# A four-layer cross-attention kernel: rotary sums on VectorE, fp32 keys and values, and a part of layer 2's keys and values moved ahead

## The chip, the cores and the metric

One Trainium2 chip with all 8 of its cores. Each core computes two of the sixteen batches and never talks to another. The metric is the device time of the slowest core, in microseconds (us). The kernel is written in direct instructions: every engine (TensorE for matmuls, VectorE, ScalarE, GpSimd, and SyncE for DMA) has its own stream of instructions, and they wait for each other through semaphores alone.

## The reference, cut to what matters

```python
x = x + tanh(g_xattn[0]) * L0_xattn(layernorm(x), ctx)      # 32 heads of 128, 4 KV heads, keys from [ctx, latents]
x = x + tanh(g_ffn[0])   * L0_ffn(layernorm(x))             # int8-like quantised gate/up/down, 512 -> 256 -> 512
x = x + tanh(g_xattn[1]) * L1_xattn(layernorm(x), ctx, pos, mask)   # 32 heads of 128, 8 KV heads, rotary, masked
x = x + tanh(g_ffn[1])   * L1_ffn(layernorm(x))             # base product + 8 routed low-rank experts
x = x + tanh(g_xattn[2]) * L2_xattn(layernorm(x), ctx)      # 16 heads of 96, 4 KV heads, keys from [ctx, latents]
x = x + tanh(g_ffn[2])   * L2_ffn(layernorm(x))             # base product + top-2 of 8 low-rank experts
x = x + tanh(g_xattn[3]) * L3_autocorrelation(layernorm(x), ctx)
x = x + tanh(g_ffn[3])   * L3_ffn(layernorm(x))             # gated, 512 -> 1376 -> 512
# layer 1's rotary step, on queries and keys:
q = q * cos[pos] + rotate_half(q) * sin[pos]
```

x and ctx are (16, 64, 512) in fp32. A core holds 2 x 64 = 128 token rows of x and as many of ctx, one row per partition, so nearly every product is a 128-row product.

## The kernel before, in words

**Tiling.** The weights come as tiles of up to 128 x 2048 fp32 (1 MB), one DMA each, through 7 raw slots (`RAW_SLOTS`), in the order of first use. A wide product is done in three passes of fp32r matmuls (L592, `three`): a weight tile is split into a high half (ScalarE copies it to fp32r, step HI, L994; the copy itself is at L992) and a low half (VectorE subtracts, step LO, L1182, subtraction at L1186), each in two instructions of 1024 columns, into one of 4 split slots; then high x high, low x high and high x low are summed in a PSUM bank by 12 matmuls (L607). A raw slot is loaded again when VectorE has done its low halves (L558).

**Attention.** Layers 0 and 1 run over 8 groups of 4 heads, layer 2 over 4 groups. A group has the steps QUERIES (three-pass product, L694), in layer 1 QROPE (rotary, VectorE L1260 to L1271 makes the two products; their sum is done by GpSimd at L1533, for the groups in `SUMMED_BY_DVE` by VectorE at L1289), QTURN (4 transposes, L714), SCORES (8 matmuls, L735; in layer 1 the mask comes first, L728), softmax on VectorE (L1308, L1317), ScalarE (L1061) and GpSimd (SCALE, L1549), PTURN (4 transposes of the probabilities, L744), PV (L756), a split of its result (ScalarE L992, VectorE L1324), and WO (three-pass product into the bank "o"). In layer 1 the probabilities of the two batches lie in a block-diagonal form that GpSimd clears first (BLANK, L1522).

**Keys and values.** KEYS (L658) and VALUES (L684). Layers 0 and 2 take them from context and latents side by side (`hid`, filled by ScalarE in SPREAD, L1008); layer 2 makes all of them after its layer norm, since the latents are needed: 24 matmuls for VALUES and 48 for KEYS. Layer 1 takes them from the context alone: four tiles, each a three-pass product, done in the stretch between layer 0's attention and layer 1's (two of them inside the tail of layer 0's attention).

**Order.** It is written out by hand as strings of words (L297 to L323) that `plan` turns into one list; each engine runs its own steps of this list in that order. `QUERIES:1:0` is the step of layer 1, group 0; `hi` and `lo` stand for the next half split that is due on ScalarE and VectorE; in BODY the letters are q QUERIES, r QROPE, t QTURN, s SCORES, n SCALE, w PTURN, v PV, o WO, each with a fixed distance to the running group. `WARM:p:12:0` is 12 matmuls of the identity whose result nobody reads. FEED0, FEED1, FEED2, MIX and FEED3 are the stretches between and after the attentions. Each of the 8 PSUM banks has a chain of users (`banks`, L179): a step that writes a bank waits until the reader named for the step before has done.

The wait of a step on a bank, as the list gives it (L184 and after):

```python
    if kind == "PTURN":
        return me("p", "act", "out")
    if kind == "PV":
        return me("v", "dve", "lo")
```

The three passes (L598 to L601), as `rhs_lo` turns them round:

```python
                passes = [(0, 0, None), (0, 1, rhs_lo), (1, 0, lhs_lo)]
                if rhs_lo is not None:
                    passes = [passes[0], passes[2], passes[1]]
```

and PV of layer 1 (L754 to L757), two full-height matmuls:

```python
                for b in range(BC):
                    v0 = kv * P if lay == 1 else b * G * hd + kv * hd
                    mm = pe.matmul(bank["v"][0:hd, b * n:(b + 1) * n], V[:, v0:v0 + hd], PT[:, b * n:(b + 1) * n],
```

An fp32 matmul of the program shows in the trace as two matmul instructions, an fp32r one and a transpose as one.

## Time and profile before

| | |
|---|---|
| median of 3 runs | 328.15 us (328.15 to 328.48) |
| the profiled execution | 327.74 us, slowest core's span 325.7 us (all cores 324.7 to 325.7) |
| TensorE busy | 291.7 us (90%), 1600 matmuls |
| VectorE busy | 258.0 us (79%) |
| ScalarE busy | 203.3 us (62%) |
| GpSimd busy | 40.1 us (12%) |
| from HBM | 67.54 MB, 208 GB/s over the span |
| chain that ended last | TensorE 53%, VectorE 24%, ScalarE 12%, issue 5%, DMA 4% |

All times inside the kernel are counted from the span's start on the slowest core of one profiled execution. A matmul's end is modelled and takes in the depth of the array, so a row of 12 matmuls reads about 0.2 us longer than the array was held; the pitch from one group's start to the next one's is the better measure. Attention of layer 0 runs to about 102 us, of layer 1 from 124 to 198, of layer 2 from 219 to 263; layer 3 follows.

### The profile page before, as it was taken

The page shows a single profiled execution, that of the slowest core. Times are in us where ns is not written, and L with a number is a line of the kernel's source. Part 1 is how long each engine was busy: PE and PEld are TensorE (multiplying, and loading weights), DVE is VectorE, ACT ScalarE, POOL GpSimd, SP SyncE. Part 2 cuts the span into 40 slices and gives each one's busy share as a digit, 9 for nine tenths or more (in the row PEclk, how much of TensorE's full clock was granted, in tenths as well). Part 3 has the DMA queues.
Part 4 walks back from the last instruction along what each step waited for, and adds up shares of the span by engine and source line. Part 5 has one row for each costly group of instructions (what it writes and reads, how often), then busy time and mean ns, then how long its engine had stood idle before and what let it go on. Part 6 is the DMA issues. An engine that isn't in the chain of part 4 may idle for free.

```text
span 325.7 us, 4662 instructions; the slowest of 8 cores (324.7 to 325.7 us)
## 1 busy us (share of the span) xinstructions
PE 291.7 (90%) x1600; PEld 241.1 (74%) x1600; DVE 258.0 (79%) x451; ACT 203.3 (62%) x412; POOL 40.1 (12%) x37
## 2 busy tenths in 40 slices
PE   1689999999999988899999989999989989489995
PEld 0478888878788875787888868789988658347883
DVE  3578658988798898999999779684688478788992
ACT  2688678689785274566988975345687752143760
POOL 0000111111300111233333200000021310000000
PEclk9999999999999995999999999999999999969999
DMA  6999999998689641979988535634455652120000
GB/s 184 321 333 334 351 334 341 344 334 291 199 261 293 229 131 55 260 238 291 343 301 298 200 100 193 251 139 164 163 176 210 234 203 59 72 97 1 2 0 32
DMA packets 11111, 68.10 MB, mean 209 GB/s; under 512 B 1360, under 2 KB 1744, under 8 KB 4048
## 3 DMA queue, kind: packets, MB, share of 16 engines
q1 hardware_dynamic: 11088, 67.81, 62.6%
q8 instruction: 13, 0.21, 0.3%
q14 instruction: 10, 0.08, 0.1%
HBM read 67.54 MB, written 0.26 MB: 208 GB/s over the span
## 4 chain that ended last, share of the span: by engine, by line
PE 53%; DVE 24%; ACT 12%; issue 5%; DMA 4%; POOL 1%; SPq 1%; ACTq 0%; DVEq 0%; POOLq 0%
PE bank_q L607 17%; PE bank_o L607 14%; DVE split L1186 10%; PE bank_s L607 6%; ACT prob L1061 5%; ACT split L992 4%; DMA raw<-in_weights 4%; PE bank_v L756 3%; PE bank_s L735 2%; PE bank_p L624 2%; DVE bias L1308 2%; PE bank_v L624 2%; DVE rotary L1269 1%; DVE OT L1324 1%; PE bank_p L744 1%
## 5 line engine op out<-in xcount | busy, mean ns | idle before, releaser
L1186 DVE TENSOR_TENSOR split<-raw,split 128x1024 fp32r<-128x1024 f32 (+3 forms) x130 | 149.2, 1178 | 17.4 <-ACT split L992 17.0
L992 ACT ACTIVATE split<-raw 128x1024 fp32r<-128x1024 f32 (+3 forms) x130 | 123.2, 1001 | 19.7 <-PE bank_o L607 8.7
L607 PE MATMUL bank_q<-split,zT 128*128 128x512 f32 (+2 forms) x312 | 80.7, 409 | 2.6 <-ACT zT L992 1.4
L607 PEld LDWEIGHTS bank_q<-split,zT 128*128 128x128 f32 x312 | 59.1, 198 | 16.9 <-ACT zT L992 2.2
L607 PE MATMUL bank_o<-split,OT 128*128 128x512 f32 (+1 forms) x240 | 60.8, 403 | 0.8 <-ACT OT L992 0.8
L607 PEld LDWEIGHTS bank_o<-split,OT 128*128 128x128 f32 (+1 forms) x240 | 44.0, 189 | 10.8 <-issue 1.4
L1061 ACT ACTIVATE prob<-bank_s,bias 128x128 f32<-128x128 f32 (+1 forms) x80 | 26.6, 345 | 22.9 <-DVE bias L1308 22.5
L1549 POOL TENSOR_TENSOR prob<-prob,sinv 128x512 f32<-128x512 f32 (+1 forms) x20 | 18.3, 914 | 171.1 <-DVE sinv L1317 171.1
L1533 POOL TENSOR_TENSOR qn<-rotary 128x512 f32<-128x512 f32 x9 | 16.9, 1883 | 46.4 <-DVE rotary L1271 45.7
L756 PE MATMUL bank_v<-PT,V 128*128 128x256 f32 (+1 forms) x80 | 20.7, 381 | 1.4 <-DVE OT L1324 1.4
L735 PE MATMUL bank_s<-KT,QT 128*128 128x128 f32 (+2 forms) x160 | 20.8, 273 | 0.3 <-DVE QT L1299 0.3
L735 PEld LDWEIGHTS bank_s<-KT,QT 128*128 128x128 f32 (+1 forms) x160 | 19.7, 192 | 1.0 <-DVE QT L1299 0.7
L1324 DVE TENSOR_TENSOR OT<-bank_v,OT 128x512 fp32r<-128x512 f32 (+1 forms) x20 | 13.7, 687 | 8.0 <-ACT OT L992 7.9
L756 PEld LDWEIGHTS bank_v<-PT,V 128*128 128x128 f32 (+1 forms) x80 | 13.6, 185 | 3.6 <-ACT PT L992 1.8
L1061 ACT ACTIVATION_READ_ACCUMULATOR prob<-bank_s,bias 128x1 f32 x80 | 16.3, 204 | 0.0
L992 ACT ACTIVATE OT<-bank_v 128x512 fp32r<-128x512 f32 (+1 forms) x20 | 12.0, 602 | 4.4 <-PE bank_v L756 4.4
L992 ACT ACTIVATE zT<-bank_t 128x256 fp32r<-128x256 f32 x12 | 3.9, 380 | 17.0 <-PE bank_t L636 17.0
L744 PE MATMUL bank_p<-ident_sb,prob 128*128 128x128 f32 x80 | 12.3, 277 | 2.3 <-POOL prob L1549 2.3
L624 PEld LDWEIGHTS bank_v<-ident_sb 128*128 128x128 f32 x116 | 13.5, 192 | 0.7 <-issue 0.4
L744 PEld LDWEIGHTS bank_p<-ident_sb,prob 128*128 128x128 f32 x80 | 9.4, 142 | 6.0 <-POOL prob L1549 4.6
L624 PE MATMUL bank_v<-ident_sb 128*128 128x128 f32 x116 | 13.7, 276 | 0.0
L714 PE MATMUL bank_t<-ident_sb,qn 128*128 128x128 f32 (+1 forms) x80 | 12.2, 274 | 1.2 <-POOL qn L1533 1.2
(213 smaller groups left out, 357.6 us busy)
## 6 DMA issues: line engine op xcount, KB each, us to landing
raw<-in_weights SPq DMA_DIRECT2D x54, 1024.0 KB, 8.7
raw<-in_weights SPq DMA_DIRECT2D x7, 768.0 KB, 5.0
inv<-in_ffn SPq DMA_DIRECT2D x1, 1152.0 KB, 23.4
four<-in_fourier SPq DMA_DIRECT2D x1, 896.0 KB, 10.3
rope_sb<-in_rope SPq DMA_DIRECT2D x1, 512.0 KB, 21.7
raw<-in_weights SPq DMA_DIRECT2D x1, 512.0 KB, 4.6
raw<-in_weights SPq DMA_DIRECT2D x1, 384.0 KB, 4.1
route_sb<-in_route SPq DMA_DIRECT2D x1, 324.0 KB, 7.7
```

The costliest lines, as they stand in the source:

```text
L607: mm = pe.matmul(out, lhs[i][a], rhs[i][b], start=first and i == a == b == 0, stop=last and i == len(lhs) - 1 and (a, b) == passes[2][:2])
L624: pe.matmul(bank[name][:, 0:P], ident[:, :], ident[:, :], start=True, stop=True)
L714: mm = pe.transpose(bank["t"][0:hd, c * P:(c + 1) * P], qn[g % 2][:, c * hd:(c + 1) * hd], ident[:, :])
L735: mm = pe.matmul(bank[o][:, t * n:(t + 1) * n], QT[g % 2][0:hd, t * P:(t + 1) * P], KT[0:hd, k0:k0 + n], start=lay != 1, stop=lay != 1 or ...
L744: mm = pe.transpose(bank["p"][:, t * P:(t + 1) * P], prob[g % 2][:, t * P:(t + 1) * P], ident[:, :])
L756: mm = pe.matmul(bank["v"][0:hd, b * n:(b + 1) * n], V[:, v0:v0 + hd], PT[:, b * n:(b + 1) * n], start=True, stop=True)
L992: act.activation(dst, src, ACT.Copy, **scaled).then_inc(act_done, one(step, event))
L1061: ins = act.activation(dst, bank["s%d" % (g % 2)][:, t * n:(t + 1) * n], ACT.Exp, bias=bias[:, c:c + 1], scale=-1.0, accum_out=ssum[:, c:c ...
L1186: dve.tensor_tensor(w[:, 1, half(i, h)], raw[i % RAW_SLOTS][:, half(i, h)], f(w[:, 0, half(i, h)]), ALU.subtract).then_inc(dve_done, one(s ...
L1324: dve.tensor_tensor(lo, bank["v"][0:hd, :].rearrange("p (b g q) -> p b g q", b=BC, g=G), f(hi), ALU.subtract).then_inc(dve_done, one(step, ...
L1533: pool.tensor_tensor(dst[:, :], turned[0][:, :], turned[1][:, :], ALU.add).then_inc(pool_done, one(step, "out"))
L1549: pool.tensor_tensor(pr, pr, inv, ALU.mult).then_inc(pool_done, one(step, "p"))
```

## The change

What it does, in the order of the diff. VectorE sums the rotary products of groups 0, 2, 4 and 6 of layer 1 (before: of group 0). Six weight tiles (layer 1's four key and value tiles, and the two second low-rank tiles `up1` and `up2`) are no longer split: their products run in one pass of fp32 matmuls straight from the raw slot, which is loaded again once the product is made. The context is loaded a second time with its two batches exchanged (`swap`), and transposed next to the latents, so that SPREAD goes. ScalarE's copies of keys and values take several instructions each. Layer 1's probabilities are no longer block-diagonal (BLANK goes): PTURN has 2 transposes, PV has 4 matmuls on halves of 64 rows, and its result lies half in bank "p" and half in bank "v". Layer 2's keys are made token by token and transposed (KTURN2), and the products of its context keys and context values move into FEED1. x is put into bank "o" by an identity matmul ahead of layer 0 (JOIN0), the gate goes into layer 0's values, and layer 0's second norm reads that bank. The order of all words is another, one BODY for each round, with other counts in WARM. FEED2, MIX and FEED3 keep their steps with `hi` and `lo` placed otherwise.

```diff
-SUMMED_BY_DVE = (0,)
+SUMMED_BY_DVE = (0, 2, 4, 6)
...
+UNSPLIT = {("k", 1, 0), ("k", 1, 1), ("up1",), ("up2",), ("v", 1, 0), ("v", 1, 1)}
...
     if kind == "PV":
-        return me("v", "dve", "lo")
+        return {o: ("dve", step, "lo") for o in ("vp" if step[1] == 1 else "v")}
...
-START = """LN:a0 TURN:a0 hi hi GATES SPREAD:a0 lo lo TURN:ctx hi lo SPREAD:ctx hi hi"""
-HEAD = ("""hi lo QUERIES:0:0 VALUES:0:0 hi lo lo hi VALUES:0:1 lo hi hi KEYS:0:0 hi lo lo hi lo lo lo KEYS:0:1 hi
-    QTURN:0:0""",
-        """hi BLANK QUERIES:1:0 hi lo lo QROPE:0 hi lo lo QUERIES:1:1 QROPE:1 QTURN:1:0""",
-        """lo SPREAD:a2 QUERIES:2:0 VALUES:2:0 hi VALUES:2:1 lo hi lo hi hi lo lo KEYS:2:0 KEYS:2:1 hi hi QTURN:2:0 lo""")
-BODY = ("""lo hi lo q w lo s o t n v hi hi hi x hi lo""",
-        """hi q lo w s lo n r lo o t v hi hi lo hi""",
-        """q lo w hi s lo n t o v hi""")
-TAIL = ("""lo QUERIES:0:7 lo hi SCORES:0:6 ROPE lo SCALE:0:6 lo PTURN:0:5 WO:0:4 hi QTURN:0:7 PV:0:5 SCORES:0:7
-    PTURN:0:6 hi hi lo SCALE:0:7 lo WO:0:5 lo hi lo hi PV:0:6 lo PTURN:0:7 KEYS:1:0 hi hi WO:0:6 hi hi lo lo lo
-    PV:0:7 lo VALUES:1:0 WO:0:7 hi lo""",
-        """PTURN:1:5 SCORES:1:6 QTURN:1:7 hi WO:1:4 lo lo SCALE:1:6 PV:1:5 hi SCORES:1:7 PTURN:1:6 hi lo WO:1:5
-    SCALE:1:7 PV:1:6 lo lo PTURN:1:7 PV:1:7 hi hi lo lo WO:1:6 WO:1:7 hi lo hi hi""",
-        """lo QUERIES:2:3 hi SCORES:2:2 lo SCALE:2:2 PTURN:2:1 QTURN:2:3 hi lo WO:2:0 hi PV:2:1 lo PTURN:2:2 SCORES:2:3
-    hi SCALE:2:3 PV:2:2 lo WO:2:1 hi PTURN:2:3 lo WO:2:2 hi lo hi PV:2:3 WO:2:3 hi hi hi lo lo""")
-BESIDE = """- - MASK HOT - -"""
-FEED0 = """OUT:0 hi hi KEYS:1:1 lo LN:f0 QUANT0 hi WARM:p:12:0 VALUES:1:1 QTURN0:0 QTURN0:1 KROPE:0 lo GATE0 lo QUANT0I
-    WARM:p:20:1 hi hi hi QTURN0:2 lo hi KTURN:0 KROPE:1 hi hi DOWN0 KTURN:1 hi LN:a1 TURN:a1"""
-FEED1 = """hi OUT:1 LN:f1 lo WARM:v:16:3 TURN:f1 MEAN1 lo lo LORA1 ROUTE1 hi SCORE1 COEF1 lo hi BASE1 HTURN1 lo BASE1LO
-    hi hi lo UP1 ADD1 LN:a2 hi WARM:v:17:4 hi lo TURN:a2 lo"""
+START = """JOIN0 LN:a0 TURN:a0 hi lo hi TURN:swap hi hi"""
+HEAD = ("""GATES lo hi hi hi lo VALUES:0:0 QUERIES:0:0 lo VALUES:0:1 hi lo lo lo hi KEYS:0:0 lo hi hi lo QTURN:0:0 hi
+    KEYS:0:1 hi lo lo hi""",
+        """hi lo QUERIES:1:0 hi lo hi lo QROPE:0 QUERIES:1:1 hi lo lo QROPE:1 hi QTURN:1:0""",
+        """QUERIES:2:0 KEYS:2:1 hi hi lo lo VALUES:2:0 hi hi QTURN:2:0 lo hi hi lo lo lo KTURN2:1""")
+BODY = ("""w lo lo q s t hi hi n o v x / lo lo q w hi s lo t n hi lo o v x / q hi lo w hi s lo t n o hi lo hi lo v x /
+    q w hi s lo t n v o x hi hi lo lo hi lo / q w hi hi s n t lo lo o hi lo hi lo v x / q w hi s t lo n hi o lo
+    v hi x lo""",
+        """q hi hi w lo s lo lo n r v t o / lo q hi w s lo n r hi v lo t o / q w hi hi s lo lo n v t o hi r lo / hi lo
+    q w hi hi s lo lo n t v o r hi / q w hi lo s hi hi n r v t o lo lo hi hi / q w hi hi lo s r n v t o hi""",
+        """q hi s w o lo n hi t v / lo q w s t o n hi hi lo lo v""")
+TAIL = ("""hi ROPE SCORES:0:6 QUERIES:0:7 hi hi PTURN:0:5 lo lo TURN:ctx lo SCALE:0:6 WO:0:4 QTURN:0:7 hi PV:0:5
+    SCORES:0:7 PTURN:0:6 WO:0:5 lo SCALE:0:7 hi PV:0:6 lo PTURN:0:7 hi hi lo lo PV:0:7 WO:0:6 WO:0:7 hi lo""",
+        """lo SCORES:1:6 QTURN:1:7 PTURN:1:5 hi WO:1:4 lo SCALE:1:6 lo PV:1:5 hi hi SCORES:1:7 lo lo PTURN:1:6 WO:1:5
+    SCALE:1:7 lo PV:1:6 hi PTURN:1:7 lo lo PV:1:7 lo hi WO:1:6 lo hi hi WO:1:7 lo""",
+        """QUERIES:2:3 hi hi PTURN:2:1 SCORES:2:2 lo QTURN:2:3 SCALE:2:2 WO:2:0 PV:2:1 hi hi PTURN:2:2 SCORES:2:3 lo
+    SCALE:2:3 lo lo PV:2:2 WO:2:1 hi hi lo lo PTURN:2:3 WO:2:2 hi PV:2:3 hi lo WO:2:3 lo""")
+BESIDE = """- - HOT MASK - -"""
+FEED0 = """hi lo LN:f0 OUT:0 VALUES:1:0 QUANT0 KEYS:1:0 WARM:p:1:0 KROPE:0 QTURN0:0 QTURN0:1 hi hi GATE0 KEYS:1:1 hi hi
+    QUANT0I lo lo WARM:p:1:1 QTURN0:2 lo VALUES:1:1 KROPE:1 DOWN0 KTURN:0 LN:a1 hi KTURN:1 TURN:a1"""
+FEED1 = """lo WARM:v:17:3 OUT:1 LN:f1 hi lo hi TURN:f1 lo MEAN1 LORA1 ROUTE1 SCORE1 BASE1 COEF1 hi lo HTURN1 hi lo
+    BASE1LO hi hi lo UP1 lo KEYS:2:0 VALUES:2:1 WARM:v:1:4 ADD1 LN:a2 TURN:a2 KTURN2:0"""
...
+            def tile_whole(name):
+
+                i = tile_at[name]
+                pe.wait_ge(tile_in[i % RAW_SLOTS], 16 * (i // RAW_SLOTS + 1))
+                return raw[i % RAW_SLOTS]
+
+            def one_pass(out, lhs, rhs, first=True, last=True):
+
+                for i in range(len(lhs)):
+                    mm = pe.matmul(out, lhs[i], rhs[i], start=first and i == 0, stop=last and i == len(lhs) - 1)
+                return mm
 
...
+            def of_tokens(out, context, w, w_lo, n):
+
+                waits = {}
+                if context:
+                    pe.wait_ge(dve_done, at("dve", ("TURN", "swap"), "lo"))
+                else:
+                    waits = transposed(("a", 2))
+                return three(out, [[(swapped_of if context else latent_of)[:, a, k] for a in range(2)] for k in range(KC)],
+                             [[w[:, a, k * n:(k + 1) * n] for a in range(2)] for k in range(KC)], **waits, rhs_lo=w_lo)
+
+            def keys_turn2(step):
+                h, hd = step[1], HD[2]
+                pe.wait_ge(act_done, at("act", ("KEYS", 2, h), "out"))
+                bank_free(step, "p")
+                for c in range(G):
+                    mm = pe.transpose(bank["p"][0:hd, c * P:(c + 1) * P], turned[h][:, c * hd:(c + 1) * hd], ident[:, :])
+                mm.then_inc(pe_done, one(step, "turned"))
 
...
+                    w = tile_whole(name)
+                    bank_free(step, o)
+                    one_pass(bank[o][:, :], [ctxTv[:, k, :] for k in range(KC)], [w[:, k * n:(k + 1) * n] for k in range(KC)]
+                             ).then_inc(pe_done, one(step, "made"))
+                    return
+                w, w_lo = tile_hi(name)
+                bank_free(step, o)
+                if lay == 2:
+                    of_tokens(bank[o][:, 0:n], h == 0, w, w_lo, n).then_inc(pe_done, one(step, "made"))
...
+                if lay == 1:
+
+                    bank_free(step, "p")
+                    for b in range(BC):
+                        for j in range(2):
+                            own, v0 = slice(j * S, (j + 1) * S), (b * 8 + kv) * P
+                            out = outputs(1)[:, 2 * j:2 * j + 2, b, :]
+                            mm = pe.matmul(out, V[own, v0:v0 + hd], PT[own, b * P:(b + 1) * P], start=True, stop=True)
+                    mm.then_inc(pe_done, one(step, "made"))
+                    return
...
+                to, of = (t[0:HD[lay], c:c + BANK].rearrange("p (i c t) -> p i c t", i=2, c=2 * BC)
+                          for t, c in ((KT, h * BANK), (bank["q%d" % h], 0)))
+                act.activation(to[:, :, 0:4:3, :], of[:, :, 0:2, :], ACT.Copy)
+                act.activation(to[:, :, 1, :], of[:, :, 3, :], ACT.Copy)
+                copy(to[:, :, 2, :], of[:, :, 2, :], step, "out")
...
+                if lay:
+                    act.wait_ge(pe_done, at("pe", ("PV", lay - 1, GROUPS[lay - 1] - 1), "made"))
+                if lay == 1:
+                    for b in range(BC):
+                        for j in range(2):
+                            ins = act.activation(V[j * S:(j + 1) * S, (b * 2 + h) * n:(b * 2 + h + 1) * n], bank["s%d" % h][b * S:(b + 1) * S, 0:n], ACT.Copy)
+                    ins.then_inc(act_done, one(step, "out"))
+                else:
+
+                    if lay == 0:
+                        act.wait_ge(act_done, at("act", ("GATES",), "gates"))
+                    by = lambda rows: dict(scale=tg[rows, 0:1]) if lay == 0 else {}
...
-            def spread(step):
...
+            def out(step):
+                if step[1] == 0:
+                    act.wait_ge(dve_done, at("dve", ("LN", ("f", 0)), "z"))
+                    copy(x[:, :], bank["o"][:, :], step, "x")
...
+                elif tag == ("f", 0):
+                    dve.wait_ge(pe_done, at("pe", ("WO", 0, GROUPS[0] - 1), "made"))
...
+                rows = bank["o"] if tag == ("f", 0) else x
...
-            def blank(step):
...
```

## Rows read from the trace of the kernel before

**Rows 1.** Busy time by stage; columns: stretch, us, each engine busy, clock, DMA.

```profile
89.00:101.00 12.00, 12.00 (x55) 9.70 (x54) 10.58 (x11) 10.05 (x14) 0.09 (x1) 1.00 0.90 261
137.00:181.00 44.00, 42.33 (x239) 35.83 (x239) 42.15 (x58) 33.91 (x83) 16.82 (x13) 1.00 0.87 283
```

**Rows 2.** The chain that ended last: start us, us, engine, tile, line, count.

```profile
15.57 0.95 ACT hid L1015
...
102.17 2.80 PE bank_q L607 x12
...
114.09 4.46 PE bank_p L624 x40
...
122.50 0.60 ACT KT L992
```

**Rows 3.** Groups of instructions, shapes kept apart: busy us, mean ns, idle before.

```profile
L1186 DVE TENSOR_TENSOR split<-raw,split 128x1024 fp32r<-128x1024 f32 x108 | 132.3, 1256 | 12.7 <-ACT split L992 12.4
...
L992 ACT ACTIVATE split<-raw 128x1024 fp32r<-128x1024 f32 x108 | 108.6, 1059 | 12.5 <-PE bank_o L607 5.0 <-PE bank_q L607 4.7 <-DMA raw<-in_weights 2.8
```

**Rows 4.** Timeline of VectorE, end of layer 0's attention.

```profile
102.21 0.75 DVE L1180 SCALAR_TENSOR_TENSOR x_sb<-bank_o,tanh_gates,x_sb 128x512 f32<-128x512 f32 x1
...
102.89 1.22 DVE L1186 TENSOR_TENSOR split<-raw,split 128x1024 fp32r<-128x1024 f32 x1
...
104.03 0.69 DVE L1202 BATCH_NORM_STATS2 ln<-x_sb 128x6 f32<-128x512 f32 x1
```

**Rows 5.** Timeline of TensorE, layer 0's feed-forward block.

```profile
110.47 0.66 PE L777 MATMUL bank_p<-ident_sb,q 128*128 128x128 f32 x4
...
119.38 1.17 PE L786 MATMUL bank_o<-split,qT 128*128 128x512 f32 x4 [0.17 <-ACT qT L1087]
...
124.42 8.79 PE L607 MATMUL bank_q<-split,zT 128*128 128x512 f32 x24 [0.47 <-ACT zT L992]
```

**Rows 6.** Granted clock (the column of 0.83 here) ahead of layer 1's queries.

```profile
123.00:124.00 1.00, 0.71 (x4) 0.42 (x4) 0.93 (x4) 1.00 (x3) 0.68 (x1) 0.83 0.00 0
```

**Rows 7.** Timeline of TensorE, layer 1's attention.

```profile
160.90 1.03 PE L756 MATMUL bank_v<-PT,V 128*128 128x256 f32 x4
...
164.56 0.60 PE L744 MATMUL bank_p<-ident_sb,prob 128*128 128x128 f32 x4
...
172.92 0.60 PE L744 MATMUL bank_p<-ident_sb,prob 128*128 128x128 f32 x4
...
191.31 1.10 PE L756 MATMUL bank_v<-PT,V 128*128 128x256 f32 x4 [1.07 <-DVE OT L1324]
```

**Rows 8.** Timeline of TensorE, products on halves of the rows, layer 2.

```profile
265.40 0.69 PE L893 MATMUL bank_p<-ctx_sb,four 64*128 64x512 f32 x1
265.41 0.69 PE L893 MATMUL bank_v<-ctx_sb,four 64*128 64x512 f32 x1
...
266.46 1.13 PE L885 MATMUL bank_s<-ctx_sb,four 128*128 128x512 f32 x2
```

**Rows 9.** Timeline of VectorE, layer 1's attention.

```profile
131.70 0.69 DVE L1289 TENSOR_TENSOR qn<-rotary 128x512 f32<-128x512 f32 x1
...
140.60 4.57 DVE L1186 TENSOR_TENSOR split<-raw,split 128x1024 fp32r<-128x1024 f32 x3
...
163.82 0.68 DVE L1324 TENSOR_TENSOR OT<-bank_v,OT 128x512 fp32r<-128x512 f32 x1
```

**Rows 10.** Timeline of GpSimd, layer 1's attention.

```profile
140.82 2.13 POOL L1533 TENSOR_TENSOR qn<-rotary 128x512 f32<-128x512 f32 x1 [0.73 <-DVE rotary L1271]
```

**Rows 11.** Timeline of TensorE, head of layer 2's attention.

```profile
219.28 2.67 PE L607 MATMUL bank_q<-split,zT 128*128 128x384 f32 x12 [0.47 <-ACT zT L992]
221.79 4.40 PE L607 MATMUL bank_s<-split,hid 128*128 128x384 f32 x24
226.03 5.80 PE L607 MATMUL bank_q<-hid,split 128*96 128x256 f32 x48
...
234.81 1.05 PE L735 MATMUL bank_s<-KT,QT 96*128 96x128 f32 x8
```

359 lines of the change are left out of this document (213 added, 146 removed).

## The prediction

> **What bounds the kernel now.** I read the busy times by stage first. In the tail of layer 0's attention TensorE is busy 12.00 of 12.00 us, in the body of layer 1's attention 42.33 of 44.00, and VectorE there 42.15 [rows 1]. So inside the attentions work taken off TensorE is time, and VectorE has little to spare in layer 1. Between the attentions it is otherwise: the chain of waits runs through norm, quantiser and small products, one after the other, and TensorE fills its time with WARM. The 40 instructions of one WARM last 4.46 us, 0.1115 us for 128 columns of fp32 [rows 2]. That gives the price of fp32: 512 columns are 4 x 0.1115 = 0.446 us an instruction, two instructions a matmul, so a tile of 4 matmuls is 3.5 us (8 x 0.446 = 3.57, a little less since the fixed part does not grow). Three passes of fp32r take 2.80 us (the row at 102.17, [rows 2]). The fp32 tile is thus 0.7 us dearer on TensorE. What it spares is elsewhere: two halves of 1.06 us on ScalarE and two of 1.26 us on VectorE per tile [rows 3].
>
> **The change part by part** (minus is a gain).
>
> Start. SPREAD's copy of 0.95 us on the chain [rows 2] goes; in its place the copies of keys and values become several. ScalarE still waits for tiles from HBM here. Between -0.95 and 0 I take -0.5. JOIN0's matmul runs while the norm and the first tile are under way. KEYS' three copies ahead of the bank that group 1's queries need cost +0.3 against one of 0.60 (bound: 0 to +0.6).
>
> Layer 0's tail. Two of layer 1's key and value products (2 x 2.80) leave a stage in which TensorE is full: -5.6. The context's four transposes come in, 4 x 0.11 = +0.45. The products had also covered the time between the last PTURN and the last PV, in which ScalarE copies the probabilities; in layer 1, where nothing covers it, TensorE waits 1.07 us there [rows 7]: +1.0. Sum -4.15.
>
> Layer 0's feed-forward stretch. Now it runs from the end of WO at 102.17 to layer 1's queries at 124.42, 22.25 us [rows 2, 5]. VectorE no longer adds x (0.75) and no longer has a split (1.22) ahead of the norm's statistics at 104.03 [rows 4], which saves 1.8 on its side. But TensorE now has all four fp32 products here, and their order sets the time: two of them, 7.0; quantised rows' transposes and gate as now, 114.09 - 110.47 = 3.6 [rows 2, 5]; a third, 3.5; two WARM of one matmul, the inner transposes, 0.7; the fourth, 3.5. So DOWN0 starts 18.3 us after WO instead of 119.38 - 102.17 = 17.2: +1.1. From DOWN0 to the queries, 5.04 us now [rows 5], the fourth product's four copies, two key copies of 0.60 [rows 2] and a split are queued on ScalarE ahead of the copy of the norm's transposes; GpSimd's clearing beside the norm goes. I take +0.1 (bound -0.4 to +1.0). Sum +1.2.
>
> Clock. The 24 matmuls of the first two queries take 8.79 us [rows 5] where 24 take 5.6 at the full clock. In the microsecond before them the mean grant is 0.83 [rows 6]: it fell from 2.4 to 1.2 GHz within it, some 4.5 us after DOWN0 began, with only two groups of transposes between. In the new order the fourth product runs right up to DOWN0, so the thin stretch is shortened to about 4 us. I take it that the clock holds. Of the 3.2 us only some 2.0 are gained, since the second pass must wait for VectorE's low half of the transposes: -2.0 (bound -3.2 to 0).
>
> Layer 1's attention. A round lasts 172.92 - 164.56 = 8.36 us [rows 7], TensorE's work without a gap. PTURN loses two of four transposes, -0.22. PV is now 4 instructions of 256 columns, 4 x 0.22 = 0.89; it becomes four pairs of 128 columns on the two halves of the rows. Such halves run side by side: the two of 265.40 and 265.41 start together, and the two pairs take 266.46 - 265.40 = 1.06 us [rows 8] where 2 x 0.446 = 0.89 would do and 1.78 would be one after the other. So PV becomes 4 x 0.1115 + 0.17 = 0.62, and 0.05 more for its front: -0.22 (bound -0.44 to 0). Over 8 groups 8 x 0.42 = -3.4. The Trainium skill, TensorEngine Tiling (Array Packing), section Tiling Modes, says that changing the tiling mode drains TensorE; that speaks against halves in the midst of full-height work, twice in each group. By that rule the 0.17 would be paid at the front as well, PV would gain 0.1, and layer 1 would give 8 x 0.32 = -2.6 in place of -3.4; the trace shows the 0.17 for pairs and way back together, and no more.
>
> PV and PTURN now share bank "p", so a PTURN waits until VectorE has made the low half of the PV before it. In the body a transpose group, WO and queries, 6 us, lie between. In the tail they don't: PTURN 6 and 7 come 1.0 and 0 us after a PV whose two halves take about 1.6 us in their queues, +0.6 and +1.2 after the copies that get shorter. +1.8. Layer 1: -1.6.
>
> The three further sums on VectorE cost 0.69 each [rows 9]. GpSimd's sum slows VectorE's splits beside it: three take 4.57 [rows 9] while it runs for 2.13 [rows 10], against 3 x 1.22 [rows 4] = 3.66 without. So a moved sum costs 0.69 and gives about 0.9 back or less; and 16 of the words `lo` stand in the six rounds where 24 stood. Nothing on the path: 0 (bound -1 to +1.5).
>
> Layer 1's feed-forward stretch. `up1` in fp32: +0.7 on the chain (its low half of the activations was covered). The two moved products of layer 2, 2 x 2.1 us (half of the 24 matmuls that start at 221.79 and end at 226.03 [rows 11]), stand where WARM was, beside the sum and the norm, and are 0.65 longer than these with the copies behind them: +0.65. WARM 17 for 16: +0.1. Sum +1.4.
>
> Layer 2's head. From the first queries to the first scores it is 234.81 - 219.28 = 15.5 us [rows 11]. Keys were 48 matmuls, 5.80 us by their row, values 4.40. Now three products of 2.1 (first queries, latents' keys, latents' values), two groups of transposes (0.9), second queries 2.1, and 0.3 for the low half: 9.5 us. The copies into the keys lie beside the second queries. -6.0. DMA has room; the two tiles are wanted 5 us earlier, and each raw slot of a fp32 tile is held until its product, which I cost at nothing since seven slots cover some 20 us; without that cover a tile of 1 MB would add its 3 us.
>
> Layer 2's groups and all behind: `up2` and another order, 0 (bound -1 to +1).
>
> Sum: -0.5 + 0.3 - 4.15 + 1.2 - 2.0 - 1.6 + 1.4 - 6.0 = -11.35. The profiled execution took 327.74 us (span 325.7 and 2.0 around it), 0.41 under the median of 328.15. So 316.4 on its own scale and 316.8 beside the median.
>
> **The rivals.**
> - The clock falls again before layer 1. For it: DOWN0, transposes and waits still fill 4 us, and ScalarE's queue may make it 5. Then its 2.0 are not gained: 318.8 us.
> - The halves and the shared bank cost nothing. For it: the two products of [rows 8] start within 0.01 us. Then PV gives 0.44, the tails lose nothing: -1.8 more in PV and -1.8 in the stalls: 313.2 us.
> - Layer 2's moved work lands on the chain: its splits come late in the norm's stretch, so that the 4.2 us are added there and not hidden. Against it: six fewer halves are due before. 316.8 + 4.2 = 321.0 us.
> - The drain rule at both ends of PV: 0.8 us less gain, 317.6 us; it lies so near that I count it with the forecast.
> - Slower than before: the shared bank binds in the body too. Seven PTURNs wait for VectorE. Now PV starts at 160.90 and its low half is done at 163.82 + 0.68 = 164.50 [rows 7, 9], 3.6 us later, and the next PTURN comes about 6 us after a PV. To eat 11.35 us and 0.7 more, each of the seven must wait 1.7 us, so the low half must come 7.7 us after PV: VectorE, with three sums more, must lag by 4 us more than now. Then 329 us or above. Against it: fewer splits in the rounds.
>
> **How the numbers follow.** Forecast 0.45, clock falls 0.30, halves free 0.12, layer 2's work on the chain 0.09, slower 0.04. The range takes in the second to fourth with the bounds: from 316.8 down by 6.5 (3.6 for halves and stalls, 1.2 more of clock, the rest from start, VectorE and layer 2) to 310.3, up by 5.2 (2.0 clock, 0.9 copies, 1.5 VectorE, 0.8 drain) to 322.0. Faster by over 0.2% (0.65 us, about what a measurement of this kernel can tell from no change) 0.95, within it 0.01, slower 0.04.
>
> **What would show it.** Right: the four fp32 products of 3.5 us between WO and layer 1's queries, that stretch still 22 to 24 us long; a round in layer 1 of about 7.9 us in place of 8.36; pairs of 64-row matmuls with equal starts; layer 2's head at 9.5 us; waits of PTURN on VectorE in layer 1's tail and not in its body; the grant at 1.00 through layer 1's first queries. Wrong: a fp32 tile well above 3.5 us, rounds still at 8.4, or layer 1's norm and layer 2's products one after the other.

## The result, and the profile after

The changed kernel took 339.22 us (median of four executions, 338.4 to 339.96), the kernel before 328.31 beside it: a ratio of 1.0348, with 1.0318 to 1.0378 as its 95% interval. **Slower by 3.5%**, where the prediction had 316.8 us and a chance of 0.95 for faster. The profiled execution took 339.39 us. The number can't be understood without one thing that the clock column shows: in each of these four executions one or two pairs of cores worked at a granted clock of 0.81 (read from the trace in the profiled execution, from a mean clock of 0.89 and longer spans in the others), and in three of the four of the kernel before none did.

The view by core (span, mean granted clock) of the changed kernel:

```profile
core 0: 337.2 us, clock 0.885
core 1: 336.2 us, clock 0.890
core 2: 320.9 us, clock 0.992
core 3: 322.8 us, clock 0.984
core 4: 337.6 us, clock 0.888
core 5: 336.2 us, clock 0.889
core 6: 324.8 us, clock 0.972
core 7: 324.2 us, clock 0.972
```

Cores 0, 1, 4 and 5 are on average 13.6 us behind the other four, which do the same work. Before, all eight lay between 324.7 and 325.7. Busy time by stretch on core 4 (columns as in [rows 1]; the first number behind the engines is the granted clock):

```profile
128.00:131.00 3.00, 3.00 (x14) 2.40 (x14) 2.97 (x6) 2.01 (x2) 0.00 (x0) 1.00 0.97 300
140.00:180.00 40.00, 39.83 (x214) 33.93 (x213) 31.98 (x48) 28.40 (x71) 6.88 (x8) 0.81 0.75 260
250.00:290.00 40.00, 38.39 (x174) 29.38 (x172) 27.31 (x59) 24.85 (x53) 6.22 (x5) 0.81 0.39 137
```

At 128 us the core is at 2.4 GHz; from layer 1's third queries (131 us) into layer 3 (294 us) it has 0.81 of that, which is neither of the two levels (1.2 and 2.4 GHz). So the prediction's steps are read on core 2, where it is 1.00 in all of these stretches. Its layer 1 by the same view, against the second row of [rows 1]: VectorE's busy time fell by 5 us, TensorE is as full as before (43.20 of 44 us, 42.33 before).

```profile
137.00:181.00 44.00, 43.20 (x265) 35.74 (x263) 36.91 (x58) 33.87 (x86) 9.83 (x10) 1.00 0.79 266
```

TensorE's timeline on core 2 (start, duration, instructions, in brackets the idle time before and what ended it). It answers to [rows 5] and the 102.17 row of [rows 2] (layer 0's feed-forward stretch), [rows 7] (layer 1) and [rows 11] (layer 2):

```profile
23.55 3.09 PE L676 MATMUL bank_q<-both,split 128*128 128x256 f32 x24 [1.45 <-ACT qn L1120]
...
31.19 3.03 PE L676 MATMUL bank_q<-split,both 128*128 128x512 f32 x12 [1.25 <-ACT KT L1120]
...
92.69 1.10 PE L875 MATMUL bank_pv<-PT,V 128*128 128x256 f32 x4 [1.07 <-DVE OT L1484]
...
99.24 3.59 PE L646 MATMUL bank_s<-raw,ctxT 128*128 128x512 f32 x8
102.67 3.60 PE L646 MATMUL bank_q<-raw,ctxT 128*128 128x512 f32 x8
...
114.21 3.60 PE L646 MATMUL bank_s<-raw,ctxT 128*128 128x512 f32 x8
117.25 1.50 PE L911 MATMUL bank_o<-split,qT 128*128 128x512 f32 x4
...
121.02 0.63 PE L773 MATMUL bank_t<-ident_sb,qn 128*128 128x128 f32 x4 [1.83 <-ACT KT L1120]
122.45 0.63 PE L706 MATMUL bank_t<-ident_sb,zn 128*128 128x128 f32 x4 [0.80 <-ACT KT L1120]
123.55 5.94 PE L676 MATMUL bank_q<-split,both 128*128 128x512 f32 x24 [0.47 <-ACT both L1120]
...
161.18 0.38 PE L852 MATMUL bank_pv<-ident_sb,prob 128*128 128x128 f32 x2
...
161.52 1.00 PE L843 MATMUL bank_s<-KT,QT 128*128 128x64 f32 x8
162.45 0.71 PE L870 MATMUL bank_pv<-PT,V 64*128 64x128 f32 x8
163.10 0.65 PE L822 MATMUL bank_t<-ident_sb,qn 128*128 128x128 f32 x4
163.51 3.05 PE L676 MATMUL bank_o<-split,OT 128*128 128x512 f32 x12
...
169.19 0.38 PE L852 MATMUL bank_pv<-ident_sb,prob 128*128 128x128 f32 x2
...
181.16 0.41 PE L852 MATMUL bank_pv<-ident_sb,prob 128*128 128x128 f32 x2 [0.36 <-DVE OT L1484]
...
186.53 0.41 PE L852 MATMUL bank_pv<-ident_sb,prob 128*128 128x128 f32 x2 [1.51 <-DVE OT L1484]
...
216.65 4.87 PE L676 MATMUL bank_q<-split,both 128*128 128x384 f32 x24 [0.39 <-ACT both L1120]
...
228.87 1.13 PE L843 MATMUL bank_s<-KT,QT 96*128 96x128 f32 x8 [2.25 <-DVE split L1342]
...
245.36 0.66 PE L852 MATMUL bank_pv<-ident_sb,prob 128*128 128x128 f32 x4 [0.77 <-POOL prob L1699]
```

What is to be seen. The fp32 tile takes 102.67 - 99.24 = 3.43 us, as priced. The fourth of them (114.21) runs right up to DOWN0 (117.25). From the end of WO to layer 1's queries it is 24.3 us (22.25 before). Two groups of transposes there wait for ScalarE's copy of the keys. A round of layer 1 takes 169.19 - 161.18 = 8.01 us (8.36 before). The transposes of the probabilities in the body (161.18, 169.19) don't wait, so the rival of a shared bank that binds there did not come about; in layer 1's tail they wait for VectorE's low half, as forecast. From layer 2's first queries to its scores it is 12.2 us (15.5 before), with a wait of 2.25. The profile puts that one down to VectorE's split; ScalarE's own timeline on core 2 shows what ended last (`KT` are the keys, `qn` the queries):

```profile
20.46 1.06 ACT L1120 ACTIVATE split<-raw 128x1024 fp32r<-128x1024 f32 x1 [1.56 <-DMA raw<-in_weights]
...
22.81 0.60 ACT L1120 ACTIVATE qn<-bank_q 128x512 f32<-128x512 f32 x1
...
224.68 3.47 ACT L1120 ACTIVATE split<-raw 128x768 fp32r<-128x768 f32 x4
228.18 0.59 ACT L1120 ACTIVATE KT<-bank_pv 96x512 f32<-96x512 f32 x1
```

The key copy that the scores need ends at 228.77; four halves stand ahead of it. In the start it is the same: the queries' copy, ready since 19.2, stands behind a half whose tile lands late.

**The balance by stage.** Below, stages are cut in TensorE's timeline of each core at the first scores of a layer and of the group with which its tail begins, and at the end of its last WO; each value is the mean of the eight cores of one profiled execution without 0.81 (the changed kernel's is the run e6_again, the last column is e14_best, both below).

| us | before | changed | change | predicted | e14_best |
|---|---|---|---|---|---|
| to layer 0's first scores | 32.71 | 34.70 | +2.0 | -0.2 | 34.81 |
| layer 0, six rounds and tail | 69.47 | 65.33 | -4.1 | -4.15 | 65.32 |
| to layer 1's first scores | 33.39 | 34.89 | +1.5 | -0.8 | 33.97 |
| layer 1, six rounds and tail | 61.95 | 61.42 | -0.5 | -1.6 | 60.00 |
| to layer 2's first scores | 36.76 | 34.83 | -1.9 | -4.6 | 34.83 |
| layer 2's groups | 28.66 | 30.16 | +1.5 | 0 | 30.16 |
| all behind | 62.38 | 62.45 | +0.1 | 0 | 62.43 |
| **span, mean** | 325.32 | 323.77 | -1.6 | -11.35 | 321.53 |
| span, slowest core | 325.69 | 325.61 | -0.1 | | 324.27 |

So there are two questions: who makes the 0.81, and where 10 of the 11 us went on cores without it.

### The profile page after: what moved, and what is told of

It is laid out like the page before. It is cut to its first block, busy times and chain, and to the rows that moved or that the text cites. A ratio compares the mean times of both kernels' runs of the same rounds, so it can differ in the third digit from the quotient of the medians.

```text
span 337.6 us, 4440 instructions; the slowest of 8 cores (320.9 to 337.6 us)
## 1 busy us (share of the span) xinstructions
PE 304.0 (90%) x1493; PEld 243.3 (72%) x1493; DVE 246.1 (73%) x438; ACT 197.6 (59%) x416; POOL 30.9 (9%) x32
## 2 busy tenths in 40 slices
DMA packets 11254, 68.35 MB, mean 202 GB/s; under 512 B 1376, under 2 KB 1760, under 8 KB 4192
## 4 chain that ended last, share of the span: by engine, by line
PE 71%; DVE 11%; ACT 8%; DMA 5%; issue 3%; SPq 1%; POOL 1%; ACTq 0%; DVEq 0%; POOLq 0%
PE bank_o L676 21%; PE bank_q L676 20%; DMA raw<-in_weights 5%; PE bank_s L843 4%; DVE split L1342 4%; PE bank_pv L875 3%; ACT split L1120 3%; PE bank_t L822 3%; PE bank_s L676 3%; PE bank_pv L693 2%; PE bank_pv L870 2%; PE bank_pv L852 2%; PE bank_o L646 2%; PE bank_s L646 1%; PE bank_q L646 1%
## 5 line engine op out<-in xcount | busy, mean ns | idle before, releaser
L1342 DVE TENSOR_TENSOR split<-raw,split 128x1024 fp32r<-128x1024 f32 (+4 forms) x118 | 136.4, 1188 | 27.9 <-ACT split L1120 27.7
L1120 ACT ACTIVATE split<-raw 128x1024 fp32r<-128x1024 f32 (+4 forms) x118 | 113.5, 1004 | 31.0 <-PE bank_o L676 15.2
L676 PE MATMUL bank_q<-split,both 128*128 128x512 f32 (+2 forms) x336 | 86.7, 412 | 3.6 <-ACT KT L1120 1.3
L676 PEld LDWEIGHTS bank_q<-split,both 128*128 128x128 f32 x336 | 66.7, 209 | 17.9 <-ACT both L1120 2.0
L1484 DVE TENSOR_TENSOR OT<-bank_pv,OT 128x512 fp32r<-128x512 f32 (+1 forms) x20 | 13.7, 687 | 12.1 <-ACT OT L1120 12.1
L676 PE MATMUL bank_s<-split,both 128*128 128x512 f32 (+2 forms) x72 | 16.8, 387 | 0.0
L1120 ACT ACTIVATE OT<-bank_pv 128x512 fp32r<-128x512 f32 (+1 forms) x20 | 12.0, 599 | 7.4 <-PE bank_pv L870 4.3
L676 PEld LDWEIGHTS bank_s<-split,both 128*128 128x128 f32 x72 | 13.8, 213 | 1.8
L875 PE MATMUL bank_pv<-PT,V 128*128 128x256 f32 (+1 forms) x48 | 13.3, 401 | 1.2 <-DVE OT L1484 1.1
L693 PEld LDWEIGHTS bank_pv<-ident_sb 128*128 128x128 f32 x88 | 12.1, 214 | 2.0 <-issue 1.6
## 6 DMA issues: line engine op xcount, KB each, us to landing
rope_sb<-in_rope SPq DMA_DIRECT2D x1, 512.0 KB, 19.5
```

The costliest lines, as they stand in the source:

```text
L676: mm = pe.matmul(out, lhs[i][a], rhs[i][b], start=first and i == a == b == 0, stop=last and i == len(lhs) - 1 and (a, b) == passes[2][:2])
L693: pe.matmul(bank[name][:, 0:P], ident[:, :], ident[:, :], start=True, stop=True)
L1120: act.activation(dst, src, ACT.Copy, **scaled).then_inc(act_done, one(step, event))
L1342: dve.tensor_tensor(w[:, 1, half(i, h)], raw[i % RAW_SLOTS][:, half(i, h)], f(w[:, 0, half(i, h)]), ALU.subtract).then_inc(dve_done, one(s ...
L1484: dve.tensor_tensor(lo, outputs(lay), f(hi), ALU.subtract).then_inc(dve_done, one(step, "lo"))
```

## The experiments

Every run is the changed kernel with one edit, unless said otherwise. A pair is one of the four pairs of cores (0 and 1, 2 and 3, ...). The last letters of a label only tell repeats apart.

### Who makes the grant of 0.81

Theory A puts it down to the fp32 products, B to the fall of the clock ahead of layer 1, C to layer 1's halves and shorter rounds, D to the sums; by E it comes whatever the kernel, by F the change makes it more frequent.

**One sum.**

```diff
-SUMMED_BY_DVE = (0, 2, 4, 6)
+SUMMED_BY_DVE = (0,)
```

> The changed kernel with only group 0's rotary sum of layer 1 on VectorE, as in the kernel before (groups 2, 4 and 6 back on GpSimd). The prediction costed these three sums at 0 (bound -1 to +1.5). Theories A, B and C (fp32 products, fall of the clock before layer 1, halves and shorter rounds in layer 1) all leave the 0.81 grant in place: 337 to 341 us on the slowest core, and layer 1's length on a core at full clock (Q12 at 130.4 to the end of attention at 193.9 us) the same within 1 us. Rival D, VectorE's sums are what makes layer 1 denser and so set the 0.81 off: no core shows it and the time falls to 323 to 327 us.

Five of six executions had one pair at 0.81 (338.7 to 345.8 us), one had none (326.3). The kernel before, beside it, took 341.5 to 360.1 us with two or three pairs in six of seven executions, and 328.6 in the seventh. D falls. Layer 1's rounds took 40.6 us against 41.0 with four sums (e6_again, below), so in the changed kernel the three sums cost 0.3 us.

**Full height.** Probabilities and PV of layer 1 as before:

```diff
-                for t in range(BC if lay == 1 else G):
+                for t in range(G):
...
-                            mm = pe.matmul(out, V[own, v0:v0 + hd], PT[own, b * P:(b + 1) * P], start=True, stop=True)
+                    v0 = kv * P if lay == 1 else b * G * hd + kv * hd
...
```

> The changed kernel with layer 1's probabilities kept as full 128-key tiles again (GpSimd clears them, four transposes, values multiplied by four instructions on all 128 rows into bank v alone), the rest of the change kept. Theory C (halves and shorter rounds of layer 1 set the 0.81 grant off): no core shows 0.81, spans 323 to 328 us, the time 325 to 330 us. Theories A (fp32 products) and B (the clock's fall and return at 124 to 127 us): a pair of cores at 0.81 in every execution, 337 to 343 us. On a core at full clock each theory expects layer 1 to be longer by 8 x 0.3 to 0.44 us less the 1.9 us of tail waits for VectorE's low half, so by 0.5 to 2 us.

Three of four executions had a pair or two (341.8 to 343.5), one had none (327.85). C falls. The rounds cost 42.3 us instead of 41.0. TensorE's timeline in one round, on core 4:

```profile
161.80 0.60 PE L854 MATMUL bank_pv<-ident_sb,prob 128*128 128x128 f32 x4
...
162.36 1.00 PE L845 MATMUL bank_s<-KT,QT 128*128 128x64 f32 x8
163.20 1.08 PE L867 MATMUL bank_pv<-PT,V 128*128 128x256 f32 x4
164.12 0.60 PE L824 MATMUL bank_t<-ident_sb,qn 128*128 128x128 f32 x4
...
170.15 0.60 PE L854 MATMUL bank_pv<-ident_sb,prob 128*128 128x128 f32 x4
```

A round of 8.35 us against 8.01. PV's pitch is 0.92 here and 163.10 - 162.45 = 0.65 on halves, -0.27; two transposes less give -0.22. But the scores ahead of PV take 0.93 in the changed kernel (161.52 to 162.45) and 0.84 here, and the transposes behind PV 0.41 (163.10 to 163.51) and 0.35. These edges take 0.15 back, at both ends together; halves and fewer transposes make a round 0.34 us shorter.

**Clock held.**

```diff
-    QUANT0I lo lo WARM:p:1:1 QTURN0:2 lo VALUES:1:1 KROPE:1 DOWN0 KTURN:0 LN:a1 hi KTURN:1 TURN:a1"""
+    QUANT0I lo lo WARM:p:1:1 QTURN0:2 lo VALUES:1:1 KROPE:1 DOWN0 KTURN:0 WARM:v:15:6 LN:a1 hi KTURN:1 WARM:v:6:7 TURN:a1"""
```

> The changed kernel with 15 WARM instructions (1.7 us) between the two key transposes and 6 (0.7 us) ahead of the norm's transposes before layer 1's first queries, where TensorE otherwise waits 1.83 and 0.80 us for ScalarE. All theories: the granted clock should hold at 1.00 through 124 to 128 us on all or nearly all cores. Theory B (the fall to half clock and its return set the 0.81 off): no core shows 0.81, spans 320 to 324 us, the time 322 to 326 us. Theories A and C: a pair of cores at 0.81 from about 132 us in every execution, 337 to 341 us; cores at full clock gain 0 to 1.5 us where the clock used to fall.

The clock stayed at 1.00 from 115 to 135 us on all eight cores, and two of four executions still had a pair at 0.81 (342.5, 343.7); the others took 328.75 and 330.15. The trace is of one of the latter, so it speaks against B but does not settle it; the trace of e18_sums_alone, below, does. The stretch to layer 1's scores was 35.5 to 36.0 us on all cores: 1.6 more than where the clock holds by itself, and no less than where it falls (35.4 on the mean of five cores of the next run). So holding the clock by filler gains nothing.

**The changed kernel again**, with no edit.

> The changed kernel once more, unaltered, beside the kernel before on one chip. In the first three experiments the kernel before also ran at 341.5 to 345.5 us, once at 360.1, in six of seven executions, each time with the granted clock of pairs of cores near 0.90 over the span (0.81 in the record of the changed kernel), so theories A to D, by which a part of the change sets the 0.81 off, are in doubt. Theory E, the 0.81 falls on pairs of cores whatever the kernel: it appears in executions of both kernels; pairs of cores without it have spans of 320 to 326 us in the changed kernel and 324 to 327 us in the kernel before, pairs with it 334 to 339 and 339 to 344, and any execution of the changed kernel without it takes 325 to 327.5 us against 328.2 to 328.6, a ratio of 0.991 to 0.997. Theory F, the change makes it more frequent: the share of pairs at 0.81 is at least twice as large in the changed kernel as in the kernel before on this chip.

Six executions, none with 0.81: 327.38 to 328.72 us, median 327.67. Beside them the kernel before took 341.2 to 342.9 us in ten of eleven, with one to three pairs at 0.81, and 328.89 in the eleventh. **E holds, F falls**, though five of the six executions lie above the 325 to 327.5 us that E named, by 1.2 at most. Over all experiments the kernel before had it in 40 of 46 executions (73 of 184 pairs; with the first series in 41 of 50 executions), the changed kernel, both series together, in 4 of 10 (6 of 40 pairs). Without it the kernel before took 328.0 to 329.3 us in six executions: like for like the changed kernel is faster by 0.2% at either end of the two ranges, which overlap, and by 0.3% in the medians (327.67 and 328.73). View by core:

```profile
core 6: 325.6 us, clock 0.972
core 7: 321.9 us, clock 0.984
```

What is new beside the kernel before is the spread: 321.9 to 325.6 us, where it was 1.0. It comes from falls to half clock. In this trace five of eight cores fall to 0.50 before layer 1 (as seven did before), the same five once more between 188 and 195, in layer 1's tail, and three between 230 and 236, at layer 2's scores; the kernel before has neither of the last two.

**The sums alone, in the kernel before.**

```diff
-SUMMED_BY_DVE = (0,)
+SUMMED_BY_DVE = (0, 2, 4, 6)
```

> The kernel before with the rotary sums of layer 1's groups 2, 4 and 6 moved from GpSimd to VectorE, and nothing else of the change. The prediction costed them at 0 (bound -1 to +1.5): layer 1's six rounds take 42.6 to 43.1 us before, its tail 19.0, and stay within 1 us of that. In the changed kernel, taking these three sums back to GpSimd left the rounds 0.3 to 0.6 us shorter and the tail equal. Rival: VectorE, busy 42.15 of 44.0 us in those rounds, becomes the bound and the rounds grow by 2 us (3 x 0.69) or more.

All four executions had pairs at 0.81 (341.6 to 344.4); in the profiled one core 4 took 339.9 us, core 3 325.1. So the 0.81 comes without fp32 keys and values and without layer 1's half-height matmuls. By stretch on core 7 (the first number behind the engines is the granted clock):

```profile
120.00:140.00 20.00, 14.97 (x72) 10.97 (x71) 19.17 (x35) 12.08 (x24) 5.47 (x5) 1.00 0.58 166
150.00:200.00 50.00, 49.02 (x232) 42.11 (x231) 38.76 (x55) 36.25 (x86) 7.92 (x8) 0.81 0.69 218
```

This core went to 0.81 at 142 us without a fall of the clock ahead of layer 1, and in e9_start, below, two cores did at 36 us, in layer 0: B falls. On the cores at full clock layer 1's rounds took 42.70 (42.92 before), its tail 19.20 (19.03): the sums on VectorE are worth nothing here.

### Layer 0's tail and the stretch to layer 1

**Keys and values split again**, three passes, at the same places, with the halves that this needs:

```diff
-UNSPLIT = {("k", 1, 0), ("k", 1, 1), ("up1",), ("up2",), ("v", 1, 0), ("v", 1, 1)}
+UNSPLIT = {("up1",), ("up2",)}
...
-FEED0 = """hi lo LN:f0 OUT:0 VALUES:1:0 QUANT0 KEYS:1:0 WARM:p:1:0 KROPE:0 QTURN0:0 QTURN0:1 hi hi GATE0 KEYS:1:1 hi hi
+FEED0 = """hi lo hi hi LN:f0 OUT:0 lo lo VALUES:1:0 QUANT0 hi hi KEYS:1:0 lo lo WARM:p:1:0 KROPE:0 QTURN0:0 QTURN0:1 hi hi GATE0 KEYS:1:1 hi hi lo lo hi hi
...
```

> The changed kernel with layer 1's keys and values and the context's transposes split into high and low halves again and multiplied in three fp32r passes at the same places of the order (sixteen more halves, eight of them ahead of layer 1's queries); the rest of the change stays. Theory A (fp32 products set the 0.81 grant off): no pair of cores at 0.81 in any execution. Theory E (it falls whatever the kernel): pairs at 0.81 as often as in the other runs. On a core at 1.00: the prediction's prices make the stretch from the end of layer 0's attention to layer 1's first scores (34.0 us where the clock holds, up to 36.2 where it falls, in the changed kernel) shorter by up to 4 x 0.63 us less what the splits cost; if the splits on ScalarE and VectorE come late it is longer, by up to 4 us.

338.5 to 340.5 us in three executions without 0.81, 349.6 in one with it: A falls, and the stretch grew by more than the 4 us named. It took 40.8 us (34.9), layer 1's rounds 44.8 (41.0). VectorE makes two more halves before the norm's statistics, and TensorE stands 4.37 us ahead of the quantised rows' transposes; on core 2 the clock is at 1.2 GHz from 110 to 117 us. With this placing of the halves fp32 is worth 11 us; with another it may be less.

**Two products back in layer 0's tail.**

```diff
-    SCORES:0:7 PTURN:0:6 WO:0:5 lo SCALE:0:7 hi PV:0:6 lo PTURN:0:7 hi hi lo lo PV:0:7 WO:0:6 WO:0:7 hi lo""",
+    SCORES:0:7 PTURN:0:6 WO:0:5 lo SCALE:0:7 hi PV:0:6 lo PTURN:0:7 KEYS:1:0 hi hi lo lo WO:0:6 PV:0:7 VALUES:1:0 WO:0:7 hi lo""",
...
-FEED0 = """hi lo LN:f0 OUT:0 VALUES:1:0 QUANT0 KEYS:1:0 WARM:p:1:0 KROPE:0 QTURN0:0 QTURN0:1 hi hi GATE0 KEYS:1:1 hi hi
+FEED0 = """hi lo LN:f0 OUT:0 QUANT0 WARM:p:1:0 KROPE:0 QTURN0:0 QTURN0:1 hi hi GATE0 KEYS:1:1 hi hi
```

> The changed kernel with one key and one value product of layer 1, still fp32, put back into layer 0's tail, as the kernel before had them; the rest stays. Layer 0's tail takes 22.93 us in the changed kernel and 25.47 before; from its end to layer 1's first scores it is 33.9 us where the clock held and 35 to 36.3 where it fell. The prediction had two products out of the tail worth 5.6 less 1.45 us there and 1.2 us of cost behind. If that is right: the tail grows by 2 x 3.43 less 1.0 (the wait for ScalarE's copy that they cover), to 28.3 to 29.5 us, and the stretch behind gets 1 to 3 us shorter, so the sum is 3 to 5 us longer. Theory L, the products in the feed-forward stretch are dearer than costed: the stretch gets over 4 us shorter and the sum is at most 2 us longer.

336.2 us in the one execution without 0.81. The tail is 28.5 us as priced, but the stretch behind it got longer, 38.5 for 34.9. TensorE's timeline and the busy view on core 4:

```profile
106.71 0.38 PE L693 MATMUL bank_pv<-ident_sb 128*128 128x128 f32 x2
116.62 1.97 PE L902 MATMUL bank_pv<-ident_sb,q 128*128 128x128 f32 x8 [9.53 <-DVE q L1504]
```

```profile
112.00:122.00 10.00, 5.38 (x24) 5.04 (x25) 6.89 (x14) 4.24 (x6) 1.28 (x1) 0.51 0.53 184
```

Without the two products TensorE has nothing to do for 9.5 us, and the clock falls to 1.2 GHz for ten. The kernel before had its other two products and 12 WARM matmuls there. So both theories miss: in the feed-forward stretch the products also keep the clock at 2.4 GHz.

**Second key transposes in bank p.**

```diff
-        return me("p" if kind == "KTURN2" else "t", "act", "out")
+        return me("p" if step != ("KTURN", 0) else "t", "act", "out")
...
-    QUANT0I lo lo WARM:p:1:1 QTURN0:2 lo VALUES:1:1 KROPE:1 DOWN0 KTURN:0 LN:a1 hi KTURN:1 TURN:a1"""
+    QUANT0I lo lo WARM:p:1:1 QTURN0:2 lo VALUES:1:1 KROPE:1 DOWN0 KTURN:0 LN:a1 KTURN:1 TURN:a1 hi"""
...
```

> The changed kernel with layer 1's second key transposes in bank p in place of bank t, and one half of a tile on ScalarE behind the norm's transposes instead of between the key copies. In the changed kernel the norm's transposes wait until 122.45 us for the copy of these keys although the norm is done at 121.05. Theory K, that copy is 0.8 to 1.4 us of the stretch from the end of layer 0's attention to layer 1's first scores: it falls from 33.9 (clock held) to 32.5 to 33.2 us, and the granted clock falls before layer 1's queries on fewer cores (5 or more of 8 in the changed kernel), since the thin stretch behind the last fp32 product is shorter. Rival: the norm's low half on VectorE or the weights' halves then bind, and the stretch stays at 33.7 to 36.3 us.

325.9 us in the execution without 0.81. The stretch took 33.5 to 34.4 us, mean 33.8 (34.9), and no core fell before layer 1. TensorE on core 5:

```profile
119.55 0.66 PE L774 MATMUL bank_pv<-ident_sb,qn 128*128 128x128 f32 x4 [0.55 <-POOL qn L1683]
120.84 0.63 PE L706 MATMUL bank_t<-ident_sb,zn 128*128 128x128 f32 x4 [0.64 <-ACT KT L1121]
121.94 1.20 PE L676 MATMUL bank_q<-split,both 128*128 128x512 f32 x4 [0.47 <-ACT both L1121]
124.00 4.93 PE L676 MATMUL bank_q<-split,both 128*128 128x512 f32 x20 [0.86 <-DVE both L1394]
```

K holds in its mechanism and misses in size (32.5 to 33.2 us was said): the queries start 1.6 us earlier, and 0.86 of it goes to VectorE's low half, as the rival has it.

**What the fall of the clock had cost.** The trace of the kernel before could have priced the clock term. There core 2 stayed at 2.4 GHz from 14 to 283 us, while core 6, the one in [rows 5] and [rows 6], was at 1.2 GHz from 123.7 to 130.5. The first queries begin at 124.46 on core 2 and at 124.42 on core 6; what follows on core 2, then on core 6 (whose queries [rows 5] has):

```profile
126.54 5.13 PE L607 MATMUL bank_q<-split,zT 128*128 128x512 f32 x20 [0.89 <-DVE zT L1233]
131.93 0.66 PE L714 MATMUL bank_t<-ident_sb,qn 128*128 128x128 f32 x4 [0.27 <-DVE qn L1289]
```

```profile
133.05 0.60 PE L714 MATMUL bank_t<-ident_sb,qn 128*128 128x128 f32 x4
```

At full clock the products wait 0.89 and 0.27 us for VectorE, and the fall costs core 6 only 1.1 us up to the first scores (34.23 from WO against 33.10). On five cores, where it lasted 3.4 us, it cost 0.15 at most (33.07 to 33.25).

### Layer 1's tail

**Bank t for two transposes.**

```diff
+def PT_BANK(lay, g):
+    return "t" if lay == 1 and g >= 6 else "p"
...
     if kind == "PTURN":
-        return me("p", "act", "out")
+        return me(PT_BANK(*step[1:]), "act", "out")
...
```

> The changed kernel with the transposes of the probabilities of groups 6 and 7 of layer 1 written to bank t in place of the shared bank p. In the changed kernel they wait 0.36 and 1.51 us for VectorE's low half of the values before them, and on some cores the granted clock falls to 0.50 for 3.4 us from 189 to 192 us on. Theory H, the shared bank makes both: on a core at 1.00 layer 1's tail (from the scores of group 6 to the end of the last product) falls from 19.51 to 17.6 to 18.2 us, and from 21.06 us where the clock fell, which it no longer does there. Rival: the transposes then wait for GpSimd's scaling of the probabilities instead and the tail stays above 19 us.

Four executions without 0.81, 324.67 to 325.80 us. The tail is 18.39 us on six cores (19.5 or 21.05) and 19.92 on two, where the clock still fell. H holds but for these two and for 0.2 us (17.6 to 18.2 was said). What is left, on core 0, is a wait for GpSimd's scaling, which the rival named:

```profile
186.25 0.44 PE L857 MATMUL bank_t<-ident_sb,prob 128*128 128x128 f32 x2 [0.87 <-POOL prob L1704]
```

### Layer 2

The sum of the two stretches, from the end of layer 1's attention to the end of layer 2's, is 65.0 us in the changed kernel and 65.4 before.

**Second key transposes first.**

```diff
-        """QUERIES:2:0 KEYS:2:1 hi hi lo lo VALUES:2:0 hi hi QTURN:2:0 lo hi hi lo lo lo KTURN2:1""")
+        """QUERIES:2:0 KEYS:2:1 hi hi lo lo VALUES:2:0 KTURN2:1 QTURN:2:0 hi hi lo hi hi lo lo lo""")
```

> The changed kernel with the second key transposes of layer 2 ahead of the query transposes and of four halves on ScalarE; nothing else moves. In the changed kernel layer 2's first scores wait 2.25 us for ScalarE's copy of these keys, which stands behind four halves (3.47 us). Theory G, this queue is where a part of the layer 2 gain went: on a core at 1.00 the stretch from the end of layer 1's attention to layer 2's first scores falls from 34.83 to 32.4 to 33.0 us, and half or more of it reaches the end of layer 2's attention (34.83 + 30.09 = 64.9 now, 62.5 to 63.8 then). Rival: the four halves are then late for the third queries and the whole stays at 64.5 to 65.2 us.

The first scores came at 32.4 us, the groups took 33.2: 65.6. G is right on the scores and falls on the sum, which lies even above the rival's 64.5 to 65.2: the 2.25 us reappear as waits of TensorE, 1.55 for ScalarE's copy of queries and 1.84 for GpSimd.

**Keys and values first.**

```diff
-        """QUERIES:2:0 KEYS:2:1 hi hi lo lo VALUES:2:0 hi hi QTURN:2:0 lo hi hi lo lo lo KTURN2:1""")
+        """KEYS:2:1 hi hi lo lo VALUES:2:0 hi hi QUERIES:2:0 KTURN2:1 QTURN:2:0 lo lo hi hi lo lo""")
```

> The changed kernel with layer 2's latents' keys and values ahead of its first queries and of their transposes in the order; nothing else moves. The run with only the second key transposes ahead brought layer 2's first scores 2.4 us forward and then lost 2.2 to 3.6 us in layer 2's groups. Theory J, the two products that were moved into layer 1's feed-forward stretch hold two of the four split buffers from 208 to 223 us, so that the halves for the third queries and the first output products start late; with keys and values first the buffers come free 2.4 us earlier: the sum of the stretches from the end of layer 1's attention to the end of layer 2's falls from 64.9 to 62.5 to 64.0 us at full clock. Rival: the halves are bound by ScalarE's and VectorE's own busy time there and the sum stays at 64.5 to 66 us.

33.3 + 32.5 = 65.8, above J's 62.5 to 64.0. VectorE's timeline on core 1:

```profile
227.17 4.08 DVE L1342 TENSOR_TENSOR split<-raw,split 128x768 fp32r<-128x768 f32 x4
231.18 0.68 DVE L1468 TENSOR_REDUCE bias<-bank_s 128x4 f32<-128x512 f32 x1
```

The scores, made by 229.5, wait for four low halves ahead of their maxima (231.18), and TensorE then 2.70 us for GpSimd's scaling.

**Low halves behind the maxima** (with the edits of e8 and e11):

```diff
-        """QUERIES:2:0 KEYS:2:1 hi hi lo lo VALUES:2:0 hi hi QTURN:2:0 lo hi hi lo lo lo KTURN2:1""")
+        """KEYS:2:1 hi hi lo lo VALUES:2:0 hi hi QUERIES:2:0 KTURN2:1 QTURN:2:0 hi hi""")
...
-        """q hi s w o lo n hi t v / lo q w s t o n hi hi lo lo v""")
+        """q hi s lo lo w o n lo lo lo hi t v / lo q w s t o n hi hi lo lo v""")
```

> The kernel with those two edits, with layer 2's keys and values ahead of its first queries, and with five low halves on VectorE behind the first scores' maxima in place of ahead of them. With keys and values first alone the first scores came 1.6 us earlier after layer 1's attention (33.27 in place of 34.83 us), but the first transposes of the probabilities then waited 2.7 us for GpSimd, which waited for VectorE, where four low halves stood ahead of the maxima, and layer 2's groups took 32.2 to 32.9 us in place of 30.1. Theory M, VectorE's queue order gave the gain back: the groups now take 30.0 to 31.0 us and the sum of both stretches 63.0 to 64.4 us instead of 64.9. Rival: the halves that are late are then missed by the products behind, and the sum is 65 us or more.

33.3 + 34.9 = 68.2 us, worse than the 65.0; 327.8 and 329.2 without 0.81 (ratio 0.9989, 0.9876 to 1.0103). M falls.

**The move undone:**

```diff
-    BASE1LO hi hi lo UP1 lo KEYS:2:0 VALUES:2:1 WARM:v:1:4 ADD1 LN:a2 TURN:a2 KTURN2:0"""
+    BASE1LO hi hi lo UP1 lo ADD1 LN:a2 WARM:v:30:4 TURN:a2"""
...
-        """QUERIES:2:0 KEYS:2:1 hi hi lo lo VALUES:2:0 hi hi QTURN:2:0 lo hi hi lo lo lo KTURN2:1""")
+        """QUERIES:2:0 VALUES:2:0 VALUES:2:1 hi hi lo lo KEYS:2:0 KEYS:2:1 hi hi QTURN:2:0 KTURN2:0 lo hi hi lo lo lo KTURN2:1""")
```

> The changed kernel with layer 2's context keys and values back behind its first queries (30 WARM instructions stand in their place beside the norm); they still multiply one set of tokens each. From the end of layer 1's attention to the end of layer 2's it takes 64.9 us in the changed kernel and 65.4 in the kernel before. By the prediction's prices the move is worth two products and one group of transposes, 2 x 2.1 + 0.45 us, less the 0.65 us that they are longer than the WARM: the sum is then 68.5 to 69.5 us without it. Theory J (four halves, and with them the scores of layer 2, wait for split buffers that the moved products hold): the move gives back most of what it takes off TensorE, and the sum is 65 to 67 us without it.

71.0 us, but the 30 matmuls of filler lasted 6.86 us and held up the norm's transposes. Inconclusive, so once more with `WARM:v:17:4`:

> The run that put layer 2's context keys and values back behind its first queries once more, with 17 WARM matmuls beside the norm in place of 30: the 30 lasted 6.86 us and TensorE came to the norm's transposes 10.2 us after the fp32 product began, where the kernel before came to them after 6.9. It took 71.0 us from the end of layer 1's attention to the end of layer 2's, so about 3 us of that were the edit's own. Prices of the prediction: the move is worth 3.6 to 4.6 us of the 64.9 us of the changed kernel, so the sum is 68.5 to 69.5 us without it. Theory J (most of it is given back to waits for split halves): 65 to 67 us.

38.3 + 30.0 = 68.35 us: the move is worth 3.4 us, a little under the 3.6 to 4.6 of the prediction's prices. J falls. TensorE waits 1.80 us there for ScalarE's copy of the first keys ahead of the second key transposes, and its groups take 30.0 us as well.

**Scores first in the tail** (with the edits of e8 and e11):

```diff
-        """QUERIES:2:3 hi hi PTURN:2:1 SCORES:2:2 lo QTURN:2:3 SCALE:2:2 WO:2:0 PV:2:1 hi hi PTURN:2:2 SCORES:2:3 lo
+        """QUERIES:2:3 hi hi SCORES:2:2 PTURN:2:1 lo QTURN:2:3 SCALE:2:2 WO:2:0 PV:2:1 hi hi PTURN:2:2 SCORES:2:3 lo
```

> The changed kernel with bank t for the last transposes of layer 1's probabilities, bank p for the second key transposes, and in layer 2's tail the scores of group 2 ahead of the transposes of group 1's probabilities, as the kernel before had them. Layer 2's groups take 30.0 to 30.3 us in every variant of the changed kernel, with the products moved or not, against 28.6 before; TensorE there waits 0.24 and 0.77 us for GpSimd's scaling ahead of the transposes. Theory N, this one place in the order makes most of the 1.4 us: the groups take 28.7 to 29.4 us and executions without the 0.81 grant 323.5 to 325.5 us, against 324.9 to 326.3 with the other two edits. Rival: the wait moves to the next transposes and the groups stay at 29.8 us or more.

324.9 to 326.0 us in the four of eight executions without 0.81. The groups took 30.4 us. N falls, the rival holds: the waits for GpSimd (0.24 and 0.77) are gone, others for ScalarE's copies (0.30, 0.59, 0.44) have come.

### The start, and the edits together

**One half later:**

```diff
-HEAD = ("""GATES lo hi hi hi lo VALUES:0:0 QUERIES:0:0 lo VALUES:0:1 hi lo lo lo hi KEYS:0:0 lo hi hi lo QTURN:0:0 hi
+HEAD = ("""GATES lo hi hi lo VALUES:0:0 QUERIES:0:0 hi lo VALUES:0:1 hi lo lo lo hi KEYS:0:0 lo hi hi lo QTURN:0:0 hi
```

> The changed kernel with one first half of a tile (of the second queries' weights) behind the first values and queries on ScalarE instead of ahead of them; nothing else moves. The changed kernel's first scores come at 34.1 us at best (33.8 to 36.3 on the cores seen) against 32.2 to 33.7 before, where the prediction had 0.2 us earlier. In its profile ScalarE stands idle 1.56 us ahead of that half, whose tile has not landed, while the finished values and queries wait behind it, and TensorE then waits 1.45 us for their copies. Theory I, this order of ScalarE's queue is the loss: the wait of TensorE ahead of the first keys goes from 1.45 to under 0.4 us and the first scores come at 32.8 to 33.4 us on the cores with the earliest tiles. Rival: the start is set by the landing of the tiles, and the first scores stay at 33.8 us or later on all cores.

All four executions had pairs at 0.81 (340.1 to 341.5). On the six cores without it the first scores came at 33.8 us (34.7), on the best at 32.15, with no wait ahead of the first keys. But layer 0's rounds grew on two cores to 42.8 and 43.1 us. I holds for the wait and on three of the six cores for the time, the rival on the other three.

**Four edits:** those of e8, e9, e10 and e11.

> The changed kernel with the four edits together: bank t for the last two transposes of layer 1's probabilities (its run took 324.7 to 325.8 us against 327.4 to 328.7 for the changed kernel on the same chip), the start's half moved, layer 2's keys and values first, and the second key transposes in bank p. If theories I, J and K hold: 1.0 + 1.5 + 1.0 us less than with the tail's bank alone, 321 to 323 us on executions without the 0.81 grant, that is 2.0 to 2.3% below the kernel before and half or more of the predicted gain of 11.35 us. If only the tail's edit holds: 324.5 to 326 us.

324.6 and 326.7 us without 0.81. Layer 0's rounds grew on several cores, to 46.2 on one, and layer 2 gave nothing; only the tail and the key transposes are left.

**Two edits:** those of e8 and e11, bank t in layer 1's tail and bank p for the second key transposes.

> The changed kernel with two of the edits alone: bank t for the last two transposes of layer 1's probabilities (19.51 or 21.06 to 18.39 us in the tail, executions of 324.7 to 325.8 us), and layer 1's second key transposes in bank p (the stretch before layer 1's scores at 33.5 to 34.4 us, no fall of the clock before layer 1 on any core). Both hold together if they are independent: executions without the 0.81 grant take 323.0 to 324.8 us, 1.2 to 1.7% below the kernel before without it (328.2 to 328.9). Rival: the slowest of eight cores is set by the start, whose first scores lie between 32.2 and 37.0 us from core to core, and the time stays at 324.7 to 326 us.

324.86 to 326.31 us in five executions without 0.81, 337.9 and 348.8 in two with it; ratio 0.9903 (0.9858 to 0.9948) to the kernel before. It beats both kernels, though it lies 0.1 to 1.5 us above the forecast's range, where the rival had it (324.7 to 326), but not for the rival's reason: core 1, the slowest, began layer 0 as the mean does and fell to 1.2 GHz before layer 1, in its tail and in layer 2. The clock fell before layer 1 on two more cores. Against bank t alone (e8_tail_bank, 324.67 to 325.80) the second edit shows no gain on the slowest core.

## Why the prediction was wrong

- **The sign.** All terms were summed at full clock, with its falls to half as the only risk. The measured 339 us is this kernel with a pair of cores at 0.81, 13 to 15 us on that pair. No rival had it: [rows 6] and the profile's clock line showed 2.4 and 1.2 GHz alone. The rival "slower than before" has the sign, but its wait did not come (no transpose waits in layer 1's body). No theory by which the change makes the 0.81 survived; the kernel before has it too. What starts it stays open.
- **The size**, also without it: 327.67 us where 316.8 was said and 322.0 was the top of the range.
- **Layer 0's tail, -4.15: right** (-4.1 with the rounds). The wait ahead of the last PV came at 1.07 us, though the profile names VectorE's low half there and not ScalarE's copy. The table cuts at the scores of group 6: the queries of group 7 (2.9 us) now lie behind this cut and ROPE's product (1.7) ahead of it. With both set off, the tail gave 3.7 and the rounds 0.4, which no term had; that the sum is met so closely is luck. Two products, in fp32, put back into the tail cost 5.6.
- **Start, -0.2: wrong by 2.2.** "KEYS' three copies ... cost +0.3" counted the copies and not their place: SPREAD's 0.95 went, but values, queries and keys now stand in ScalarE's queue behind halves, one of which waits for its tile. 1.45 and 1.25 us show as TensorE's waits; with one half moved the mean start came 0.9 us earlier, so the rest is argued.
- **Feed-forward stretch and clock, +1.2 - 2.0: wrong by 2.3.** DOWN0 came 18.0 us after WO (18.3 said), and where the clock held, the stretch grew by 0.9 (33.10 to 34.03). The clock was the mis-sized step, twice: its fall had cost the kernel before 1.1 us at most and 0.3 in the mean of eight cores, where -2.0 was to be gained, and in the changed kernel (e6_again) it held on three cores of eight only and cost 1.4 on the other five, so the rival of 0.30 was the likelier case. The +0.1 for the copies behind DOWN0 was too small: the key copies through bank t are 1.1 us with the part of the clock that goes with them (e11_kturn).
- **Layer 1, -1.6: measured -0.5.** The round fell to 8.01 (7.9 said), the sums cost 0.3 at most, and VectorE's waits in the tail came, 0.36 and 1.51 (1.8 said). What failed is that the tail's thin stretch lets the clock fall to half, 1.5 us on five cores. PV on halves gave less than said, 0.12 net of both edges in place of 0.22 (and 0.22 twice is 0.44 a group, where the sum has 0.42). The Trainium skill, TensorEngine Tiling (Array Packing), section Tiling Modes, says that a change of tiling mode drains TensorE; the 0.15 at the two edges agrees with that, and the 0.34 per round is what that rule's line of the prediction made of it (0.32).
- **Layer 1's feed-forward and layer 2's head, -4.6: measured -1.9.** The move itself is worth 3.4 us. What failed is "the copies into the keys lie beside the second queries": they lie behind four halves, 2.25 us. In the runs that took this wait away (e7_kt_first, e10_head2, e12_all, e15_lo_behind) it came back behind the scores.
- **Layer 2's groups, 0: measured +1.5.** Waits for GpSimd, or for ScalarE when that is mended. In all variants the groups stayed at 30 us or above, with the products moved or not. Both engines' queues of halves are the likely cause, argued, not shown; the new order of the words in layer 2's body was not put back by itself.

## What to carry to other kernels

Where every engine works off a list in order, price a moved or added instruction by what stands ahead of it in its queue, not by its duration: in the start and in layer 2's head some 4 of the 10 us show as waits for copies that stand behind halves. Taking such a wait away isn't yet a gain: in the start 0.9 us came back, in layer 2 nothing. A stretch in which TensorE thins out can cost its wait and then the clock behind it (in layer 1's tail 1.1 and 1.5 us), so count the stalls that a change creates beside the stages that it shortens; and price a fall of the clock by a core of the same trace that did not have it, here 1.1 us where 2.0 was taken. And look at the clock of every core in every execution before a ratio is explained: here a ratio of 1.035 came from an event that both kernels have.

## What the runs showed of the hardware

The 0.81 falls on two neighbouring cores together, in one to three of the four pairs, and on others in the next execution. It began at 131 to 132 us in the changed kernel's first trace, at 36 us in e9_start's (layer 0's rounds 47.9 us in place of 42.4), and lasted in the first to 294 to 296 us, across two short falls to 1.2 GHz (at 195 and 243 us on core 4) and through 191 to 195 us, where TensorE is busy 1.93 of 4 us. In e13_undo_l2 it ended at 181 us, in the midst of layer 1's rounds. The Trainium skill, TensorE: Matmul & The Clock Gate, Part 1, tells of a limiter that takes a whole die to 13/16 once three of its cores run dense matmuls. The level agrees (0.81); the extent does not here, since cores 2 and 3 stayed at 1.00 beside 0 and 1, with the same work, and the measurement decides.
